# Audio tower on eight cores: row parameters spread by a matmul, keys and values as separate products, new orders, banks and eviction engines

**Profiler page.** One profiled execution on the slowest core, in us unless ns is written; L12 is line 12 of the kernel. 1 busy time (PEld: TensorE's weight loads), 2 busy tenths in 40 slices (PEclk: granted clock), 3 DMA queues, 4 the chain that ended last, 5 costly groups with the idle time before them and its releaser, 6 DMA issues.

```text
span 63.3 us, 1459 instructions; the slowest of 8 cores (61.9 to 63.3 us)
## 1 busy us (share of the span) xinstructions
PE 56.1 (89%) x431; PEld 37.1 (59%) x431; DVE 47.2 (75%) x228; ACT 31.4 (50%) x101; POOL 12.7 (20%) x25
## 2 busy tenths in 40 slices
PE   5999799799999989999999999997999999999000
PEld 3778688657688769966554665532643552658000
DVE  0095799949376998999799899985899767989200
ACT  2601372599999895499975577800485000000000
POOL 2030079650003538351200000000000000270000
PEclk9999999999999999999999999999999999999996
DMA  0788879100000000000000013320099898000310
GB/s 0 219 160 198 206 158 319 57 5 10 0 5 0 0 0 0 10 0 0 0 0 0 10 29 106 127 68 12 16 261 142 220 226 138 6 0 0 83 46 2
DMA packets 4269, 4.49 MB, mean 71 GB/s; under 512 B 633, under 2 KB 4134, under 8 KB 4262
## 3 DMA queue, kind: packets, MB, share of 16 engines
q1 hardware_dynamic: 3910, 4.13, 27.8%
q10 hardware_dynamic: 352, 0.27, 1.4%
HBM read 4.11 MB, written 0.29 MB: 69 GB/s over the span
## 4 chain that ended last, share of the span: by engine, by line
PE 36%; DMA 31%; DVE 12%; SPq 5%; issue 4%; ACT 3%; DVEq 0%
DMA cbc<-c_dram 15%; PE bank L463 10%; DMA c_dram<-cT 8%; DMA x_in<-in_x 8%; PE bank L419 7%; PE bank L477 5%; PE bank L401 4%; SPq L279 4%; PE bank L390 3%; PE bank L408 2%; DVE prod L936 2%; PE bank L314 2%; DVE prod L928 2%; DVE bn L747 2%; PE bank L392 1%
## 5 line engine op out<-in xcount | busy, mean ns | idle before, releaser
L463 PE MATMUL bank<-xT,w_sb 64*128 64x248 f32 (+1 forms) x96 | 15.2, 454 | 0.0
L615 ACT ACTIVATE hid<-bank,part 128x248 f32<-128x248 f32 (+1 forms) x26 | 12.7, 533 | 4.6 <-PE bank L463 4.5
L477 PE MATMUL bank<-hid,w_sb 128*64 128x248 f32 (+1 forms) x104 | 14.5, 425 | 0.1
L919 DVE TENSOR_SCALAR hid<-bank,part 128x248 f32<-128x248 f32 (+1 forms) x22 | 11.7, 561 | 0.8 <-PE bank L463 0.6
L641 POOL TENSOR_TENSOR rstd<-vin,half 124x2 f32<-124x2 f32 x12 | 8.4, 707 | 16.2 <-DVE vin L766 8.6
L477 PEld LDWEIGHTS bank<-hid,w_sb 128*64 128x64 f32 x104 | 7.0, 137 | 6.7 <-issue 2.5
L463 PEld LDWEIGHTS bank<-xT,w_sb 64*128 64x128 f32 x96 | 8.6, 186 | 3.3 <-issue 1.0
L314 PE MATMUL bank<-const-bfloat16-1.0 128*128 128x256 bf16 x46 | 8.6, 322 | 0.8 <-PEq L1037 0.8
L314 PEld LDWEIGHTS bank<-const-bfloat16-1.0 128*128 128x128 bf16 x46 | 5.2, 116 | 2.7 <-issue 1.1
L671 POOL TENSOR_TENSOR total<-acc,prod 128x248 f32<-128x248 f32 x2 | 1.5, 740 | 25.0 <-DVE acc L951 24.6
L928 DVE SCALAR_TENSOR_TENSOR prod<-bank,part,cbc 128x248 f32<-128x248 f32 (+1 forms) x9 | 5.0, 559 | 0.9 <-DMA cbc<-c_dram 0.4
(11 more groups left out here) (99 smaller groups left out, 74.9 us busy)
## 6 DMA issues: line engine op xcount, KB each, us to landing
cbc<-c_dram SPq DMA_DIRECT2D x8, 124.0 KB, 4.3
cbc<-c_dram SPq DMA_DIRECT2D x4, 248.0 KB, 5.1
w_sb<-in_w1T SPq DMA_DIRECT2D x4, 128.0 KB, 4.2
w_sb<-in_w2T SPq DMA_DIRECT2D x1, 512.0 KB, 5.1
x_in<-in_x SPq DMA_DIRECT2D x4, 125.0 KB, 4.9
out<-o SPq DMA_DIRECT2D x4, 56.0 KB
part<-in_by_part ACTq DMA_DIRECT2D x1, 206.0 KB, 2.9
rowp<-in_by_row SPq DMA_DIRECT2D x1, 116.5 KB, 5.3
```

The source lines that it names most:

```text
L463: last = nc.tensor.matmul(product(name)[:, cols], w1_sb[half_rows(e2), slot, :], xT[s][half_rows(e2), :], start=True, stop=True)
L477: last = nc.tensor.matmul(ps[C * e2:C * e2 + C, 0:cols.stop - cols.start], w2_sb[:, 2 * pair + e2, k, :], hid[2 * (SLOTS * s + slot) + e2] ...
L615: last = nc.scalar.activation(hid[2 * (SLOTS * s + slot) + e2][:], product(name)[:, cols], ACT.Relu, bias=b1_sb[:, unit:unit + 1])
L919: last = nc.vector.tensor_scalar(hid[2 * (SLOTS * s + slot) + e2][:], product(name)[:, cols], b1_sb[:, unit:unit + 1], 0.0, ALU.add, ALU.max)
```

**Old kernel.**

| | us |
|---|---|
| median of 3 runs (lowest, highest) | 65.55 (64.71, 65.85) |
| the profiled execution's own time | 65.13 |
| span of its slowest core (all cores) | 63.3 (61.9 to 63.3) |
| TensorE matmuls busy | 56.1 (89%) |
| VectorE busy | 47.2 (75%) |
| ScalarE busy | 31.4 (50%) |
| GpSimd busy | 12.7 (20%) |

**Task.**

```
def reference(x, ...):          # x: 32 rows x 250 x 128, float32
    # token layer: sign of x and of the kernel, convolution over 3 taps to 64 channels, batch norm
    y = conv_general_dilated(ste_sign(x), ste_sign(kernel), window_strides=(1,), padding='VALID', ...)
    h = (y + bias - moving_mean) * rsqrt(moving_var + 1e-3) + beta           # 32 x 248 x 64

    # attention (one head of 64), on the normalised rows
    a = _layernorm(_layernorm(h)) * ln1_g + ln1_b
    q, k, v = split(a @ qkv_w + qkv_b, 3)
    p = softmax(einsum('bnc,bmc->bnm', q, k) + rel_bias) * scale
    o = einsum('bnm,bmc->bnc', p, v) @ proj_w + proj_b
    h = h + _layernorm(o) * ln2_g + ln2_b

    # mixture of 8 experts, the two largest gates of each position are weighed, 256 hidden units each
    f = _layernorm(h)
    combine = top-2 softmax of (f @ Wg.T + bg), spread over 8 experts
    for e in range(8):
        out = out + combine[..., e:e+1] * (relu(f @ W1[e].T + b1[e]) @ W2[e].T + b2[e])
    return h + out
```

**Change tried.**

- The row parameters (233 numbers) are loaded to one partition (`row_one`), ahead of the second row of x. TensorE spreads them over 128 partitions with a product by ones (`row_spread`), and ScalarE evicts it to `rowp`. Before, a DMA wrote the 128 copies.
- `keys_values` becomes `keys` and `values`, each with banks of its own, so that keys and scores no longer stand behind the value matrix.
- The orders of all engines' instructions and the use of the banks are new, and so are the counts of semaphores that depend on the order (`ORDER`, `nth`; one set of semaphores now serves the three normalisations). Rows no longer go in the order 0, 1, 2, 3 everywhere, and the combine weights of steps 1 and 2 are transposed one right after the other, ahead of the second layer of most pairs.
- Evictions move. VectorE takes keys 2 and 3, values 1, one transposed probability tile (1), transposed rows 1 and 2, three residual sums and one centring; it evicts 9 first-layer units in place of 15, and ScalarE 23 in place of 17. GpSimd takes three sums of products and keeps one residual sum and one of the last sums.
- The two halves of the last sum (`finish_half`, `finish`) are calls of their own, and row 0's now stand at the very end.
- Idle matmuls: 24 at the start as before, and 24 within the order where there were 22.

```diff
@@ -23,6 +23,7 @@
 NJ = 2
 T = SEQ // NJ
 STEP_ROWS = (1, 2, 1)
+DIRECT = (3,)
 STEPS = len(STEP_ROWS)
 ROWS_OF = [range(sum(STEP_ROWS[:s]), sum(STEP_ROWS[:s + 1])) for s in range(STEPS)]
 STEP_OF = [s for s in range(STEPS) for _ in ROWS_OF[s]]
@@ -43,16 +44,43 @@
 
 
 BANKS = [
-    "inv qkvT kkW zT0 zT1 kv1_0 kv2_1 pT5 at2 w1_0 w1_13 gate1_0 y0 y2 w1_32".split(),
-    ("conv0 vW kv0_0 s2 pT1 at0 s6 xT0 gate0_0 w1_4 w1_27 cT0 w1_19 w1_44 last0 cT2 w1_33 out0 last1 last2 "
-     "out1").split(),
-    "conv1 conv2 conv3 kv1_1 pT0 pT4 s7 pT6 w1_1 w1_26 xT3 gate2_0 cT1".split(),
-    "kv0_1 s3 s4 pT2 w1_37 w1_20 w1_17 y4 y6 y10 out2".split(),
-    "s0 s5 pT3 at1 gate0_1 w1_5 xT1 w1_12 gate1_1 w1_36 w1_41 w1_16".split(),
-    "s1 zT3 kv3_0 pT7 at3 y1 w1_28 w1_31".split(),
-    "zT2 kv2_0 w1_9 xT2 w1_22 w1_25 w1_18 w1_45 w1_40 w1_29 w1_30 out3".split(),
-    "kv3_1 w1_8 w1_23 w1_24 gate2_1 w1_21 y5 y9 y8 last3".split(),
+    "rows conv3 v1_0 k3_1 s6 pT5 w1_1 gate0_1 xT2 gate2_0 w1_36 w1_27 w1_18 cT2 last0 w1_41 last3".split(),
+    "conv0 k0_0 v1_1 k2_0 s4 at3 w1_12 gate2_1 w1_37 w1_26 w1_19 cT1 y2 w1_40 last1".split(),
+    "inv zT0 s1 pT0 v3_1 at0 at1 xT3 w1_33 gate1_0 w1_30 w1_24 y4 w1_45 out2".split(),
+    "qkvT k0_1 zT3 k3_0 s7 pT6 at2 gate0_0 w1_8 xT1 gate1_1 w1_31 w1_25 y5 w1_44 out1".split(),
+    "conv1 v0_1 pT1 v3_0 pT7 pT3 w1_4 w1_9 cT0 w1_17 w1_20 w1_22 y9 out0".split(),
+    "vW v0_0 zT2 k2_1 s5 pT4 w1_0 y0 w1_29 last2".split(),
+    "conv2 zT1 k1_0 v2_0 s2 pT2 w1_5 y1 w1_28 y8 out3".split(),
+    "kkW s0 k1_1 v2_1 s3 xT0 w1_13 w1_32 w1_16 w1_21 w1_23 y6 y10".split(),
...
+ORDER = {
+    "normalise_in": "0 1 3 2",
+    "stats": "0.0 0.1 0.2 0.3 1.0 2.0 1.3 1.2 2.3 1.1 2.2 2.1",
+    "moments": "0.0 0.1 0.3 0.2 1.0 2.0 1.3 1.2 2.3 1.1 2.2 2.1",
+    "variance": "0.0 0.1 0.3 0.2 1.0 2.0 1.3 1.2 2.3 1.1 2.2 2.1",
+    "power": "0.0 0.1 0.3 0.2 1.0 2.0 1.3 1.2 2.3 1.1 2.2 2.1",
+    "exps": "1 0 7 6 5 4 2 3",
...
@@ -285,9 +314,9 @@
 
             sp.dma_start(chan[:], by_chan).then_inc(s_chan, 16)
             load_x(0)
+            sp.dma_start(row_one[:], by_row_in.unsqueeze(0)).then_inc(s_row, 16)
             load_x(1)
             load_x(2)
-            sp.dma_start(rowp[:], by_row_in.partition_broadcast(128)).then_inc(s_row, 16)
             load_x(3)
             for i, (lo, hi) in enumerate([(0, HANKEL_ROWS), (HANKEL_ROWS, T)]):
...
+                pe.wait_ge(s_gain, 1)
+                fills(nc.tensor.matmul(ps[0:T, 0:C], ones[:, 0:T], diag_inv[:], start=True, stop=True), "inv")
+
+            def row_spread(warm=0):
+
+                ps = free("rows", warm)
+                pe.wait_ge(s_row, 16)
+                fills(nc.tensor.matmul(ps[:, 0:R_ALL], ones[0:1, :], row_one[:], start=True, stop=True), "rows")
 
             def qkv_weights(warm=0):
...
-                banks = [free(f"kv{b}_{j}", warm if j == 0 else 0) for j in range(NJ)]
+            def keys(b, warm=0):
+
+                banks = [free(f"k{b}_{j}", warm if j == 0 else 0) for j in range(NJ)]
                 wait_drained(pe, "kkW")
+                wait_drained(pe, f"zT{b}")
+                for j in range(NJ):
+                    fills(nc.tensor.matmul(banks[j][:, 0:T], kkW[half_rows(j), :], zT[b][half_rows(j), :],
+                                           start=True, stop=True), f"k{b}_{j}")
+
+            def values(b, warm=0):
+
+                banks = [free(f"v{b}_{j}", warm if j == 0 else 0) for j in range(NJ)]
                 pe.wait_ge(s_vw, 1)
                 wait_drained(pe, f"zT{b}")
                 for j in range(NJ):
-                    nc.tensor.matmul(banks[j][:, 0:T], kkW[half_rows(j), :], zT[b][half_rows(j), :], start=True, stop=True)
-                for j in range(NJ):
-                    fills(nc.tensor.matmul(banks[j][0:T, 128:256], zT[b][half_rows(j), :],
+                    fills(nc.tensor.matmul(banks[j][0:T, 0:2 * C], zT[b][half_rows(j), :],
                                            vW[half_rows(j), :, :].rearrange("p i c -> p (i c)"),
-                                           start=True, stop=True), f"kv{b}_{j}")
+                                           start=True, stop=True), f"v{b}_{j}")
 
             def scores(b, warm=0):
 
                 banks = [free(f"s{NJ * b + j}", warm if j == 0 else 0) for j in range(NJ)]
-                pe.wait_ge(s_kk, b + 1)
+                for j in range(NJ):
+                    wait_drained(pe, f"k{b}_{j}")
                 for j in range(NJ):
                     fills(nc.tensor.matmul(banks[j][0:T, 0:SEQ], zT[b][half_rows(j), :], kk[b][half_rows(j), :],
                                            start=True, stop=True), f"s{NJ * b + j}")
 
             def prob_T(i, warm=0):
                 ps = free(f"pT{i}", warm)
-                pe.wait_ge(s_exp, i + 1)
+                pe.wait_ge(s_exp, nth("exps", i))
                 for k in range(NJ):
                     last = nc.tensor.transpose(ps[0:T, k * T:(k + 1) * T], prob[i][:, k * T:(k + 1) * T],
...
@@ -518,15 +559,15 @@
             pe.wait_ge(s_const, 1)
             pe.wait_ge(s_part, 16)
             pe.wait_ge(s_chan, 16)
-            inv_rows(); conv(0, warm=1); shift(0); qkv_weights(warm=1); conv(1); shift(1); attn_weights(warm=3)
-            value_weights(); conv(2, warm=1); shift(2); z_T(0, warm=7); conv(3, warm=1); shift(3); z_T(1)
-            keys_values(0); keys_values(1); scores(0); z_T(2, warm=2); scores(1); keys_values(2); z_T(3); prob_T(0)
-            prob_T(1); scores(2); attend(0); prob_T(2); prob_T(3); prob_T(4, warm=2); keys_values(3); attend(1)
-            prob_T(5); scores(3); attend(2, warm=1); prob_T(6, warm=2); x_T(0); prob_T(7, warm=1); gate(0)
-            attend(3); w1(2); w1(0); w1(4); x_T(1); w2(1); x_T(2); w1(6); w1(11); w1(13); gate(1); w1(12); x_T(3)
-            comb_T(0); w2(0); w1(9); gate(2); w1(18); w1(22); comb_T(1); w1(10); w1(20); w2_last(0); w2(5); w2(2)
-            comb_T(2); w1(14); w1(16); w1(8); w1(15); out_all(0); w2(4); w2_last(1); w2(9); w2(6); w2(8); w2_last(2)
-            w2(10); w2_last(3); out_all(2); out_all(1); out_first(3); out_last(3)
+            row_spread(); conv(0); inv_rows(); shift(0); qkv_weights(warm=4); conv(1, warm=6); value_weights()
+            shift(1); conv(2); attn_weights(); conv(3); z_T(0); shift(2); shift(3); keys(0, warm=1); values(0)
+            scores(0, warm=3); z_T(1); values(1, warm=6); z_T(3); prob_T(1); z_T(2); prob_T(0); keys(1); keys(3)
+            keys(2); values(3); values(2); scores(3); scores(2); attend(0); prob_T(7); scores(1); prob_T(6); prob_T(5)
+            prob_T(4, warm=1); attend(3, warm=2); prob_T(2); prob_T(3, warm=1); attend(2); x_T(0); attend(1); w1(0)
+            w1(2); w1(6); gate(0); w2(0); w2(1); x_T(3); x_T(2); w1(4); w1(16); gate(2); x_T(1); comb_T(0); w1(18)
+            gate(1); w1(8); w1(13); w1(15); w1(10); w1(9); w1(12); w1(11); comb_T(1); comb_T(2); w2(4); w2(5); w2(2)
+            w2(6); w2_last(0); w2(9); w1(14); w1(20); w1(22); w2_last(2); w2(8); w2(10); w2_last(1); w2_last(3)
+            out_all(0); out_all(2); out_first(3); out_all(1); out_last(3)
 
 
...
+            def row_spread_out():
+                drain("rows", rowp[:], product("rows")[:, 0:R_ALL])
+
...
 
             def keys_out(b):
                 for j in range(NJ):
-                    wait_filled(act, f"kv{b}_{j}")
-                    last = nc.scalar.activation(kk[b][:, j * T:(j + 1) * T], product(f"kv{b}_{j}")[:, 0:T], ACT.Copy)
-                last.then_inc(s_kk, 1)
+                    drain(f"k{b}_{j}", kk[b][:, j * T:(j + 1) * T], product(f"k{b}_{j}")[:, 0:T])
 
             def values_out(b):
                 for j in range(NJ):
-                    drain(f"kv{b}_{j}", v[b][:, j, :], product(f"kv{b}_{j}")[0:T, 128:256])
+                    drain(f"v{b}_{j}", v[b][:, j, :], product(f"v{b}_{j}")[0:T, 0:2 * C])
 
             def exps(i):
...
@@ -621,15 +663,14 @@
                 act.dma_start(out_rows[b][HANKEL_ROWS:T], o_sb[b][HANKEL_ROWS:T]).then_inc(s_out, 16)
 
             act.wait_ge(s_part, 16)
-            inv_rows_out(); qkv_weights_out(); centre_in(0); attn_weights_out(); centre_in(1); z_T_out(0)
-            centre_in(2); z_T_out(1); keys_out(0); centre_in(3); keys_out(1); values_out(0); values_out(1)
-            z_T_out(2); exps(0); exps(1); keys_out(2); prob_T_out(0); prob_T_out(1); exps(2); exps(3); exps(4)
-            z_T_out(3); prob_T_out(2); prob_T_out(3); exps(5); values_out(2); prob_T_out(4); keys_out(3)
-            values_out(3); prob_T_out(5); centre_ffn(0); exps(6); exps(7); prob_T_out(6); x_T_out(0); prob_T_out(7)
-            centre_ffn(1); gate_exp(0); relu(4); centre_ffn(2); relu(0); relu(9); x_T_out(1); centre_ffn(3)
-            x_T_out(2); relu(1); relu(13); relu(22); relu(26); relu(24); comb_T_out(0); gate_exp(1); x_T_out(3)
-            relu(18); relu(37); gate_exp(2); relu(45); comb_T_out(1); relu(21); relu(41); comb_T_out(2); relu(28)
```

(159 more changed lines are left out.)

83 lines of the change are left out of this document (42 added, 41 removed), and 13 rows, old and new, of the table ORDER.

**Outcome.** The edit saved 2.8% of the run time.

The changed kernel takes 64.25 us (median of 4 runs, 63.15 to 65.05), the kernel before 65.59 us (64.71 to 65.85) beside it. The ratio of the undisturbed runs is 0.972, with a 95% interval of 0.964 to 0.980: 1.3 to 2.4 us less. The profiled execution took 64.69 us. Its cores span 61.3 us in the mean, where the four runs have 60.9 to 62.1, and 60.1 to 62.9 us one by one (62.2, 61.5, 61.3, 60.4, 60.1, 62.9, 61.2, 60.5), where those of before span 61.9 to 63.3.

A forecast was written before the change was run, and what follows sets the result against it. TensorE was taken as the bound from row 1's convolution to the second layer's last product. Terms -0.2 - 0.7 - 0.5 + 0.4 + 0.5 gave -0.5 us, with more idle time won -0.7: 64.8 us, range 63.2 to 66.6.

The forecast's parts named there:

- The end of the computation: Behind the last product: VectorE has one weighing and seven finishing operations instead of a weighing and five, 0.5 to 0.6 us more.
- The start: Before row 1's convolution: the 116 KB broadcast leaves the DMA queues, 0.2 us off; the spreading matmul falls into the wait.
- Attention: Behind row 1's convolution: idle matmuls fall from 20 to 14, 0.7 us off; scores not awaiting the value matrix win more.
- The 0.4 us that I charged for VectorE's longer list: In attention: VectorE takes keys, values and residuals and keeps its row normalisations, 0.4 us of new TensorE waits.
- The middle: Transpose of step 2's combine weights: comes earlier, so its 0.47 us wait for a weighing that waited for a DMA goes.
- the danger I had named: First layer and attention: step 1's combine weights return too late and stop TensorE, scores are delayed; together 2 us, 67.1 us.

**Why the forecast held, and where it was wrong.**

The prediction was 64.8 us (63.2 to 66.6), from a sum of -0.7 us; measured were 64.25 us against 65.59 and a ratio of 0.972 (0.964 to 0.980). The size was off by a factor of two, the class held likeliest (within 2%, 0.46) was not the one that came (faster, 0.36), and the largest term of the real sum was not in it. That the time lies in the range is in part luck: the stretches that the sum covered gave -0.4 us in place of -0.7, with errors of 1.6 us at the start and 1.0 us in attention that nearly cancelled, and -0.85 us came from a stretch that it took as fixed.

**The main cause.** TensorE's instructions are loaded in pieces of 16 KB by DMA, and in the kernel before the fourth load (at 58.7 to 60.4 us) ran among the last stores. In the changed kernel this load starts 2.7 to 4.4 us earlier on half the cores, ahead of the stores, and 0.6 to 2.5 us earlier on the others, while the stores are being issued. The end of the span (from VectorE's last instruction on) went from 3.96 to 3.11 us in the mean of eight cores, two thirds of the 1.26 us that the spans lost. Cutting the 24 idle matmuls at the start of the kernel before into 48 halves, with no other edit, moved the load ahead of VectorE's end, shortened that end to 2.60 us and gave 64.09 us, ratio 0.974 (0.964 to 0.984), while every other stretch stayed or grew. Joining them into 12 instead left the load where it was and the time at 65.54 us, ratio 1.000. Joined in the changed kernel, they left six cores without a fourth load; these ended 2.6 to 2.7 us after VectorE, the two that kept it after 3.3 and 3.5. The Trainium skill, "Runtime: NRT & Kernel Launch", section "Instruction fetch mechanics", says that the sequencer refills its instruction memory in 16 KiB blocks over a DMA queue of its own while it executes, and that the cost of crossing such a boundary is mostly hidden. The trace agrees on the size (four loads of 16 KB) and on hidden for the three loads in mid-kernel, where TensorE's waits name only VectorE and ScalarE; the fourth cost some 1.4 us, in the stores.

**The end of the computation: right in kind, too large, and not the end.** I charged 0.5 us for two more finishing operations of VectorE behind the last product. Measured from the second layer's end to VectorE's: 1.91 to 2.22 us, +0.30. TensorE's transposition of row 0's sum, 0.37 us, left the stretch before for the end, so that the whole move costs next to nothing. I stopped reading at VectorE's last instruction and took the 4 us behind it as fixed. That is the step that failed: these 4 us held a load that could be moved out of them, and they fell by 0.85 us, although row 0's stores, some 0.25 us, had been added.

**The start: wrong.** I took 0.2 us off for x of row 1 arriving earlier, let the spreading product fall into the wait for it, and put the idle matmuls moved ahead of row 1's convolution (ten in place of one) at nothing. The wait of 0.38 us that I read was one of the slowest core alone; on the other seven the two convolutions started 1.31 us apart, without it. In the changed kernel the signs of row 1 stand later in VectorE's queue and waited for nothing, while the idle matmuls ran in full. From the first convolution to that of row 1 it took 2.60 us in place of 1.36. The first one came 0.13 us later, which is no more than its mean moves between kernels that start alike (5.82 to 5.96 us).

**Attention: right in kind, too small.** I took 0.7 us for six idle matmuls fewer (at the 0.13 us each that I read it should have been 0.8) and some 0.2 us for idle time. From the convolution of row 1 to the first layer it took 16.49 us in place of 17.96, -1.48 us. Between 10 and 25 us TensorE's idle time on core 0 fell from 0.73 to 0.14 us (busy 14.27 and 14.86 us). The 0.4 us that I charged for VectorE's longer list did not show: no wait of TensorE for VectorE is left in that stretch. With the start it makes -0.11 us in all: work was moved forward, not taken away.

**The middle: half right.** I took 0.47 us for a wait at the transpose of step 2's combine weights. The slowest core had it; cores 2 and 7 lost 0.8 and 0.7 us at another product whose bank a weighing drains, and the other five took 31.1 to 31.3 us for the stretch where these three took 32.0 to 32.1. The stretch fell by 0.60 us in the mean, of which 0.37 is row 0's transposition that moved to the end (it ran from 47.81 us to the next product's start at 48.18). On the slowest core the wait that went was followed by one of 0.59 us, at a first-layer product whose bank is drained by a weighing that waits for the broadcast weights of step 1. That is the danger I had named (those weights return too late, up to 2 us together with delayed scores); it came, but small and on two cores. Moving step 2's combine weights forward alone, in the kernel before, gave 65.78 us, ratio 1.004: the waits for weighings were exchanged for others. So the small rest, 0.2 to 0.3 us, belongs to the order as a whole; which part of it is open.

**The spreading of the row parameters.** With them written by a DMA again, the changed kernel took 70.96 us, since its VectorE needs them ahead of the first eviction: TensorE waited 1.7 to 3.2 us on five cores, and their clock then stood at half for 10 to 14 us. It makes the new order possible. What the spreading would give under the order before wasn't tried.

**Open.** Why the same program makes its last load at 54.6 to 56.1 us on four cores and at 56.9 to 58.5 us on the others, and what sets that load off, the runs don't show. Nor do they show which of the edits moved it: the changed kernel has both another order of TensorE's instructions and a few more of them (435 recorded matmuls, 431 before).

**What to carry to other kernels.**

Read the span behind the last computing instruction as a stage of its own, with its DMA share: a trickle there is time that the rows of the computing engines don't show. Where the list of DMA queues shows loads of instructions, look when the last one runs; here 24 matmuls more ahead of it, at a place where the engine waits anyway, were worth as much as a reordered kernel. And compare all cores stretch by stretch, because the slowest core of one execution mixed a late start, a wait that the others didn't have and a late load, and hid all three.
